# The last batch's routing and the splits of the expert weights: which engine splits which units, and when

### Which function is being tuned?

```python
x = x + tanh(g_xattn[0]) * attention(layernorm(x), ctx, Wq, Wk, Wv, Wo)   # 16 heads of 128
# the second half, on T = 2048 tokens, 8 experts, 2 of them per token
hs = layernorm(x).reshape(T, 512)
logits = hs @ router_gate.T
probs = softmax(logits)
topk_scores, topk_idx = top_k(probs, 2)
topk_scores = topk_scores / sum(topk_scores)
for each (token, expert) pair, sorted by expert:
    inter = hs[token] @ expert_gate_up[e]            # 512 -> 512, gate and up interleaved
    row = (inter[1::2] * silu(inter[0::2])) @ expert_down[e]   # 256 -> 512
    out[token] += row * score
x = x + tanh(g_ffn[0]) * out
```

### What does the change do?

GpSimd makes the low halves of units 0 to 10 (11 units) and nothing behind them; its counts for the last batch are made inside the last slot. VectorE makes units 11 to 17 between its h rows and its picks, after two small instructions on constants that stood behind its splits before, units 18 and 19 after the lists of experts, and units 20 to 23 after the first low half of tile 0's rows. ScalarE makes high halves 6 to 13 ahead of the last transposes, 14 to 17 between them, and the rest behind. TensorE no longer waits for all units: a new semaphore, `experts_ready`, counts whole experts; it is raised by 6 at once, then by 1 for each further expert. Tile 0 waits for its own expert, tile 1 for all eight.

```diff
--- before.py
+++ after.py
@@ -66,7 +66,9 @@
     RANGE = 2 * T
     UNIT = 2
     WEIGHT_UNITS = E * KW // UNIT
-    UNITS_OF_DVE = (7, 8, 10)
+    UNITS_OF_POOL = 11
+    UNITS_AMONG = 7
+    EXPERTS_AMONG = (UNITS_OF_POOL + UNITS_AMONG) * UNIT // KW
     NEVER = -3.0e38
     ROUND = 1.5 * 2 ** 23
     FIRST_ROUTED = 7
@@ -317,6 +319,7 @@
         experts_listed = sem("experts_listed")
         weights_loaded = [sem(f"weights_loaded{e}") for e in range(E)]
         weights_high = sem("weights_high")
+        experts_ready = sem("experts_ready")
         weights_low_pool = sem("weights_low_pool")
         weights_low_dve = sem("weights_low_dve")
 
@@ -380,7 +383,7 @@
         WEIGHT_STEPS = {
             N - 1: [(("pv", 4), [("w_high", 0), ("w_low", 0)]), (("ot", 0), [("w_high", 1), ("w_low", 1)])],
             N: [(("pv", 0), [("w_high", 2), ("w_low", 2)]), (("pv", 3), [("w_high", 3), ("w_low", 3)]),
-                (("pv", 5), [("w_high", 4), ("w_low", 4)]), (("pv", 7), [("w_high", 5)])]}
+                (("pv", 5), [("w_high", 4), ("w_low", 4)]), (("pv", 7), [("w_high", 5), ("counts", 0)])]}
         LAST_W_LOW = 4
 
         def kinds(steps, *of):
@@ -726,7 +729,7 @@
                     elif kind == "w_low":
                         w_low(i)
                     elif kind == "counts":
-                        make_counts(routed_batch(n))
+                        make_counts(B - 1 if n == N else routed_batch(n))
                     elif kind == "h_store":
                         c = routed_batch(n)
                         pool.wait_ge(h_ready, QT * (c + 1))
@@ -742,10 +745,8 @@
                             pT_high, ST * (n - 1) + i + 1, pT_low[1])
 
             over_slots(slot)
-            make_counts(B - 1)
-            for u in range(LAST_W_LOW + 1, WEIGHT_UNITS):
-                if u not in UNITS_OF_DVE:
-                    w_low(u)
+            for u in range(LAST_W_LOW + 1, UNITS_OF_POOL):
+                w_low(u)
             pool.wait_ge(h_stored, 16 * (B - 1))
             pool.wait_ge(last_h_stored, 16)
             pool.wait_ge(gains_stored, 16 * B)
@@ -880,21 +881,24 @@
 
             over_slots(slot)
             nc.scalar.activation(spare, eps, ACT.Sqrt).then_inc(table_swapped, 1)
-            for u in range(6, 9):
+            for u in range(6, 13):
                 w_high(u)
             h_std(B - 1)
             act.wait_ge(out_bank_free, 1 + QT * N)
             nc.scalar.dma_start(x2_v[B - 1], acc[:]).then_inc(acc_moved, 16)
+            w_high(13)
             act.wait_ge(counts_ready, B)
-            for t in range(QT):
+            for t, units in enumerate(((), (14, 15), (16, 17), ())):
                 act.wait_ge(hT_done, QT * (B - 1) + t + 1)
                 high(last_hT[:, t], turn_banks[t], hT_ready)
+                for u in units:
+                    w_high(u)
             act.wait_ge(h_ready, QT * B)
             nc.scalar.dma_start(h_v[B - 1], last_h[:]).then_inc(last_h_stored, 16)
-            for u in range(9, 14):
+            for u in range(18, 22):
                 w_high(u)
             second_exp(B - 1)
-            for u in range(14, WEIGHT_UNITS):
+            for u in range(22, WEIGHT_UNITS):
                 w_high(u)
             tiles["scalar"](act)
 
@@ -1196,10 +1200,13 @@
             h_rstd(c)
             for t in range(QT):
                 h_row(c, last_h, acc, t)
-            for u in UNITS_OF_DVE:
-                w_low(u)
             step(nc.vector.tensor_scalar(d["begins"], d["begins"], 0.0, None, ALU.is_ge))
             step(nc.vector.tensor_scalar(d["lower"], d["lower"], 0.0, None, ALU.is_ge))
+            for u in range(UNITS_OF_POOL, UNITS_OF_POOL + UNITS_AMONG):
+                w_low(u)
+            dve.wait_ge(weights_low_pool, UNITS_OF_POOL)
+            dve.wait_ge(weights_low_dve, UNITS_AMONG)
+            dve.sem_inc(experts_ready, EXPERTS_AMONG)
             dve.wait_ge(acc_moved, 16 * 2 * B)
             dve.wait_ge(logits_done, QT * B)
             pick_first(c, ps_oT[:, 0:QT * E].rearrange("p (t e) -> p t e", t=QT))
@@ -1213,7 +1220,18 @@
             fold(c)
             list_slots(d)
             list_experts(d)
-            tiles["vector"](dve)
+            first = UNITS_OF_POOL + UNITS_AMONG
+            for u in (first, first + 1):
+                w_low(u)
+
+            def split_rest():
+                for u in range(first + 2, WEIGHT_UNITS):
+                    w_low(u)
+                    if (u + 1) * UNIT % KW == 0:
+                        dve.wait_ge(weights_low_dve, u + 1 - UNITS_OF_POOL)
+                        dve.sem_inc(experts_ready, 1)
+
+            tiles["vector"](dve, split_rest)
 
         @block.tensor
         def _(pe):
@@ -1409,10 +1427,8 @@
             pe.wait_ge(map_ready, 1)
             pe.wait_ge(folded, B)
             pe.matmul(ps_proj[0][:, 0:TILES], token_of[:], d["tile_of"], start=True, stop=True).then_inc(slots_done, 1)
-            pe.wait_ge(weights_low_pool, WEIGHT_UNITS - len(UNITS_OF_DVE))
-            pe.wait_ge(weights_low_dve, len(UNITS_OF_DVE))
             pe.wait_ge(experts_listed, 2)
-            tiles["tensor"](pe)
+            tiles["tensor"](pe, experts_ready, E)
 
 
 def expert_programs(nc, sem, h_rows, sums, ident, views, T, TILES):
@@ -1526,7 +1542,7 @@
         actT_of(TILES - 1, (TILES - 1) % 2)
         down_of(TILES - 1, (TILES - 1) % 2)
 
-    def of_vector(dve):
+    def of_vector(dve, split_rest):
         def hT_of(j, parity):
             dve.wait_ge(hT_high, j + 1)
             nc.vector.tensor_tensor(hT[1], ps_hT[parity], hT[0].bitcast(F32), ALU.subtract).then_inc(hT_low, 1)
@@ -1544,6 +1560,7 @@
         def step(j, parity):
             if isinstance(j, int) and j == 0:
                 hT_of(0, 0)
+                split_rest()
             if inside(j, 1, TILES):
                 actT_of(j - 1, 1 - parity)
             dve.wait_ge(silu_ready, j + 1)
@@ -1556,7 +1573,7 @@
         over_tiles(dve, step)
         actT_of(TILES - 1, (TILES - 1) % 2)
 
-    def of_tensor(pe):
+    def of_tensor(pe, experts_ready, experts):
         def hT_of(j, parity):
             pe.wait_ge(gathered[parity], 16 * (j // 2 + 1))
             if inside(j, 2, TILES):
@@ -1595,6 +1612,11 @@
                 actT_of(j - 1, 1 - parity)
             e = expert[j]
             pe.wait_ge(hT_low, j + 1)
+            if j == 0:
+
+                pe.wait_ge(experts_ready, e + 1)
+            elif j == 1:
+                pe.wait_ge(experts_ready, experts)
             for k in range(KT):
                 if k == 2 and j + 1 < TILES:
                     load_expert(j + 1)
```

### Where does the old version spend its time?

One profiled execution on the slowest core, in us unless ns is written; L12 is line 12 of the kernel. 1 busy time (PEld: TensorE's weight loads), 2 busy tenths in 40 slices (PEclk: granted clock), 3 DMA queues, 4 the chain that ended last, 5 costly groups with the idle time before them and its releaser, 6 DMA issues.

```text
span 2141.6 us, 29599 instructions
## 1 busy us (share of the span) xinstructions
PE 2050.0 (96%) x10558; PEld 1727.6 (81%) x10558; DVE 1496.0 (70%) x2188; ACT 1098.0 (51%) x1975; POOL 831.9 (39%) x570
## 2 busy tenths in 40 slices
PE   7999999999999999999999999999999999738998
PEld 6888888888888888888888888888888888536786
DVE  5777667777777778777777687866677786782332
ACT  4555555565555544555555545654556455533333
POOL 1333333353333333443333333533333323563554
PEclk9999999999999999999999999999999999959999
DMA  4656545546555544547565535445454344814554
GB/s 133 148 128 148 123 119 114 138 107 163 125 140 139 138 114 111 120 107 177 126 168 123 134 93 116 111 123 148 119 138 119 103 105 94 259 66 81 101 99 73
DMA packets 247855, 267.25 MB, mean 125 GB/s; under 512 B 101080, under 2 KB 183000, under 8 KB 247712
## 3 DMA queue, kind: packets, MB, share of 16 engines
q1 hardware_dynamic: 236816, 241.35, 45.6%
q0 software_dynamic: 9552, 21.93, 5.2%
q10 hardware_dynamic: 1344, 2.10, 0.3%
HBM read 113.16 MB, written 21.82 MB: 63 GB/s over the span
## 4 chain that ended last, share of the span: by engine, by line
PE 85%; DVE 7%; DMA 4%; issue 2%; ACT 1%; SPq 1%; POOL 0%; POOLq 0%; DVEq 0%; ACTq 0%
PE ps_proj L21 13%; PE ps_proj L23 13%; PE ps_proj L22 13%; PE ps_scores L21 6%; PE ps_scores L22 6%; PE ps_scores L23 6%; PE ps_oT L21 5%; PE ps_oT L22 5%; PE ps_oT L23 5%; PE ps_out L21 3%; PE ps_out L22 2%; PE ps_out L23 2%; DMA tile_rows<-h_rows,tile_rows 1%; DMA out_dram<-e_y,tile_rows 1%; DVE pT_lo L916 1%
## 5 line engine op out<-in xcount | busy, mean ns | idle before, releaser
L706 POOL TENSOR_TENSOR pT_lo<-moved,pT_hi 128x512 fp32r<-128x512 f32 x252 | 325.5, 1302 | 670.5 <-ACT pT_hi L763 633.1
L813 ACT ACTIVATE probs<-ps_scores,neg_max 128x1024 f32<-128x1024 f32 x252 | 281.3, 1116 | 130.2 <-DVE neg_max L1082 111.2
L1082 DVE TENSOR_REDUCE neg_max<-ps_scores 128x1 f32<-128x1024 f32 x256 | 313.5, 1225 | 35.0 <-PE ps_scores L23 23.3
L1089 DVE STREAM_TRANSPOSE blocks<-probs 128x1024 f32<-128x1024 f32 x252 | 311.3, 1235 | 0.0
L21 PE MATMUL ps_proj<-wvp_hi,ctxT_hi 128*128 128x256 f32 x1024 | 291.1, 284 | 7.9 <-DVE kT_second_lo L916 5.9
L763 ACT ACTIVATE pT_hi<-moved 128x512 fp32r<-128x512 f32 x504 | 277.5, 625 | 39.5 <-DMA moved<-blocks 32.7
L23 PE MATMUL ps_proj<-wvp_hi,ctxT_lo 128*128 128x256 f32 x1024 | 290.2, 283 | 0.0
L22 PE MATMUL ps_proj<-wvp_lo,ctxT_hi 128*128 128x256 f32 x1024 | 290.1, 283 | 0.0
L916 DVE TENSOR_TENSOR v_lo<-ps_proj,v_hi 128x256 fp32r<-128x256 f32 x256 | 106.3, 415 | 165.3 <-ACT v_hi L763 164.4
L21 PEld LDWEIGHTS ps_proj<-wvp_hi,ctxT_hi 128*128 128x128 f32 x1024 | 196.0, 191 | 17.9 <-DVE kT_second_lo L916 6.5
L21 PE MATMUL ps_oT<-pT_hi,v_hi 128*128 128x512 f32 x512 | 204.0, 399 | 4.1 <-DVE pT_lo L916 3.9
(11 more groups left out here) (279 smaller groups left out, 4423.7 us busy)
## 6 DMA issues: line engine op xcount, KB each, us to landing
moved<-blocks SPq DMA_DIRECT2D x1008, 128.0 KB, 2.4
wqk_raw<-in_L_xattn_Wk_dram SPq DMA_DIRECT2D x64, 256.0 KB, 3.4
wqk_raw<-in_L_xattn_Wq_dram SPq DMA_DIRECT2D x64, 256.0 KB, 3.2
wv_raw<-in_L_xattn_Wv_dram SPq DMA_DIRECT2D x32, 512.0 KB, 4.9
wo_raw<-in_L_xattn_Wo_dram SPq DMA_DIRECT2D x64, 256.0 KB, 2.6
w_raw<-_ffn_expert_gate_up_dram SPq DMA_DIRECT2D x16, 512.0 KB, 6.6
stage<-in_ctx_dram SPq DMA_DIRECT2D x96, 64.0 KB, 2.4
stage<-in_x_dram SPq DMA_DIRECT2D x4, 1024.0 KB, 5.9
```

Source lines behind the costliest of these rows:

```text
L706: nc.gpsimd.tensor_tensor(out, whole, high.bitcast(F32), ALU.subtract).then_inc(ready, 1)
L813: nc.scalar.activation(probs[:, i % 2] if n < N - 1 else last_probs[:, i], ps_scores[i % 2][:], ACT.Exp, bias=neg_max[:, ring, i:i + 1], a ...
L1082: nc.vector.tensor_reduce(neg_max[:, ring, i:i + 1], ps_scores[i % 2][:], AX_X, ALU.max, negate=True).then_inc(max_ready, 1)
L1089: nc.vector.transpose(blocks[:, :, i].rearrange("p c k j -> p k c j"), probs[:, i % 2].rearrange("p (k c j) -> p k c j", c=NB, j=BLK)).the ...
```

### How fast was the old version?

| what | value |
|---|---|
| median of 3 runs | 2144.26 us |
| the profiled execution's own time | 2143.62 us |
| its span in the trace | 2141.6 us |
| TensorE busy | 2050.0 us (96%) |
| VectorE busy | 1496.0 us (70%) |
| ScalarE busy | 1098.0 us (51%) |
| GpSimd busy | 831.9 us (39%) |

### What did the forecast say?

The prediction took the last batch's routing, a serial chain of small VectorE instructions, as the bound. Terms 21.6 - 2.2 + 1.2 - 0.5 gave 20.1 us off, 2144.3 to about 2124; predicted 2124.5 us, range 2120.5 to 2131.

### Faster or slower?

New time over old: 0.9903, so faster.

The changed kernel takes 2123.99 us, the median of 4 runs (2122.71 to 2126.04), against 2144.26 us before (with one more run than above, 2144.15 to 2147.44): a ratio of 0.9903, with a 95% interval of 0.9886 to 0.992. The profiled execution took 2123.48 us, and its span is 2121.7 us, 19.9 us less than the 2141.6 us of before.

The account below looks back on a forecast made before the run.

Parts of the forecast that it names:

- a sum of 20.1 us off: Whole kernel: 21.6 - 2.2 + 1.2 - 0.5 = 20.1 us off, from 2144.3 to about 2124 us.
- The main step: Last routing chain: eleven VectorE instructions wait for GpSimd splits; about 23.8 us falls to 2.2, freeing 21.6 us.
- TensorE's ranks: Middle of the routing chain: ranks take 3.6 us, longer than the gains beside them, so about 2.2 us shows.
- GpSimd's moved splits: Ahead of the picks: back to back until about 1879, under CAST and h_row, starting the transposes about 2.5 us later.
- The logits behind them: After the delayed transposes, ahead of the picks: logits would end near 1888 us.
- VectorE's seven splits: Ahead of the picks: seven in place of three, 1.18 us each, 8.3 us in all, ending near 1890 us.
- The two instructions on constants: L1201 and L1202, on VectorE: would free another 4 us.
- The splits beside tile 0: Four VectorE splits, 4.8 us, would fit behind tile 0's slow first products; 0.5 us allowed, including two before it.
- The strongest rival: Routing chain: 2 us instructions aren't GpSimd's doing; added splits and later logits cost 4 us, 2148 us; chance of slower 0.02.

### Why was the prediction right, and which steps were off?

The forecast was 2124.5 us, from a sum of 20.1 us off; measured were 2123.99 us and 20.27 us off. That the total is met within 0.5 us is partly luck: in the two traces the stretches that the change acts on became 21.1 us shorter, 1 us more than the sum, and the changed kernel reached the end of the attention's inner part 1.2 us later for reasons outside the change.

**The main step held: VectorE's 2 us instructions were waits for GpSimd.** Before the change GpSimd split weights beside the last routing chain, with instructions of about 2.3 us. Eleven small VectorE instructions of that chain took 1.8 to 2.35 us each, 23.8 us in all. With GpSimd gone the same ones take 0.16 to 0.29 us, and the chain from the picks (its first instructions, which choose each token's experts) to the first gather of expert rows fell from 34.78 to 15.64 us. That is 19.14 us of the 20, the main cause of the result. It was forecast as 21.6 us less 2.2 for TensorE's ranks (the short matmuls that the chain needs in its middle), which come to light: 19.4. VectorE now waits 2.52 us for them. Experiments show that GpSimd is the cause and doesn't merely stand beside it. Six useless GpSimd subtractions put back beside the chain of the changed kernel made the stretch 11.99 us longer (2132.23 us in all, 0.9958 of the kernel before, where the changed kernel has 0.9903), by making six instructions 2.0 to 2.3 us long that had taken 0.19. The same elements in 24 short subtractions, 0.68 us each, made it 7.67 us longer and left no instruction above 0.76 us. So the wait is for the end of GpSimd's current instruction. It isn't a shared bandwidth, the instructions' own cost, or ScalarE: with ten of the splits of the kernel before replaced by memsets, tensor_tensor fell from 1.87 to 2.34 us to 0.16 to 0.23, with ScalarE's work in its place.

The Trainium skill says this in "SBUF — State Buffer", section "Who interferes with whom": VectorE and GpSimd share a pair of ports under an exclusive lock that is held for a whole instruction, which a VectorE instruction needs when it has two SBUF inputs or runs in a two-port mode, as tensor_scalar and cast can. The traces agree: a tensor_tensor of 128x32 took 2.24 us beside GpSimd and 0.19 alone, a reduce 0.19 in both cases. The section also says that a VectorE instruction with two SBUF inputs doesn't contend with a GpSimd instruction that only writes. The run with memsets agrees: tensor_tensor 0.16 to 0.23 us, while tensor_scalar still took 0.91.

**Ahead of the picks the sum was 0.9 us too small, and two of its steps were off in opposite directions.** It took 1.2 us off for the stretch from the last attention product to the picks; measured were 2.12 (27.50 to 25.38 us). Points in time of the changed kernel are given here 1.21 us earlier than its trace has them, as that much was there before the change acts. GpSimd's moved splits were forecast to delay the first transposes by 2.5 us, and did so by 2.76: the CAST took 1.56 us where it had taken 0.25, and the four h rows 5.63 where they had taken 1.92. The logits behind them were forecast to end near 1888 us. This step was under-sized: they ended at 1888.88, as TensorE also sat idle for 1.37 us between the first two transposes, waiting for the second h row. VectorE's seven splits, priced at 8.3 us, took 8.04, and ended at 1888.89 where 1890 was forecast. So logits and splits now end together, 1.1 us earlier than the later of them was forecast, and the picks begin 0.2 us behind both. The forecast took the splits alone to set that time. The two instructions on constants, forecast to free 4 us, went from 4.58 to 0.36 us.

**The splits beside tile 0 held.** They were forecast to hide behind its slow first products, with 0.5 us allowed. Tile 1's first product comes 13.52 us after the first gather (1905.94 to 1919.46), against 13.13 before: 0.39 us of the 0.5. With those four splits put ahead of the tiles instead, tile 0 started 3.08 us later after the gather, and the kernel took 2125.65 us; its ratio to the kernel before, 0.9923, isn't clear of the changed kernel's 0.9903, so it is the trace that shows this, not the total.

**The strongest rival did not come.** It said 2148 us, if the 2 us of these instructions weren't GpSimd's doing; they took 0.16 to 0.29 us as soon as GpSimd was gone.

Left open: whether GpSimd's last three splits could be kept out from under the CAST and the h rows at no cost elsewhere. It wasn't tried.

### What carries over to other kernels?

A serial chain of tiny VectorE instructions is bad company for long GpSimd instructions: each link with two SBUF inputs, or a tensor_scalar between tiles of SBUF, can wait for a whole GpSimd instruction, so 0.2 us of work shows as 2 us. In a profile it looks like a busy VectorE; compare the durations of one form with and without GpSimd beside it. Move GpSimd's work to where VectorE reads PSUM or reduces: before the change, a tensor_tensor of 128x32 with one input in PSUM took 0.19 us while a GpSimd split ran, and reduces took 0.19 us beside the added subtractions. If it can't move, shorter GpSimd instructions bound each wait, though not their number.

### What did the runs show of the hardware that was not expected?

A GpSimd memset, which reads nothing, still holds up tensor_scalar: 0.91 us beside memsets of 128x1024 (9.64 us for ten), against 0.17 alone, while scalar_tensor_tensor with two SBUF inputs took 0.17 in the same place. Replacing GpSimd reads by writes saved 14.34 us of the chain, taking GpSimd away 19.14.

Cutting GpSimd's instructions in four shortened the damage only from 11.99 to 7.67 us, and 2.17 us of that difference is hold-up that hid behind TensorE's ranks. Almost every VectorE instruction that can be held up then met one: 23 took 0.34 to 0.76 us each.
